# A graph-attention layer with experts: row sum by a ones column in V, a last quarter of the keys in full fp32, and part of an addition moved from GpSimd to VectorE

## The edit

V gets two more columns, ones and zeros, so that the product with the probabilities gives the row sum in column 256; the sums taken with the exponentials and GpSimd's `total` go. The last quarter of the keys (quarter 3, blocks 12 to 15 of V) is kept in fp32 and multiplied in one fp32 product for each block instead of three fp32r passes, so it needs no rests. VectorE does the last 512 of the 2048 columns of the addition that GpSimd did. The reciprocal is taken from the product's bank.

```diff
+    FULL_Q = QUADS - 1
+    SPLIT_T = FULL_Q * JQ
+    POOL_COLS = 3 * N // 4
...
-        v_hi = at("v_hi", LOW, [P, T, D], F32R)
-        v_lo = at("v_lo", LOW + 16 * K, [P, T, D], F32R)
+        v_hi = at("v_hi", LOW, [P, SPLIT_T, DX], F32R)
+        v_lo = at("v_lo", LOW + 13 * K, [P, SPLIT_T, DX], F32R)
+        v_full = at("v_full", LOW + 26 * K, [P, T - SPLIT_T, DX])
...
+        pt_full = at("pt_full", C + FULL_Q * BANK * 4, [P, BANK])
...
+            pool.memset(v_hi[:, :, D:D + 1].bitcast(F32), 1.0).then_inc(ones_col, 1)
+            pool.memset(v_full[:, :, D:D + 1], 1.0).then_inc(ones_col, 1)
+            pool.memset(v_hi[:, :, D + 1:DX].bitcast(F32), 0.0).then_inc(ones_col, 1)
+            pool.memset(v_full[:, :, D + 1:DX], 0.0).then_inc(ones_col, 1)
+            pool.memset(v_lo[:, :, D:DX].bitcast(F32), 0.0).then_inc(ones_col, 1)
...
-                    cols = slice(half * N // 2, (half + 1) * N // 2)
+                    cols = slice(half * N // 2, POOL_COLS if half else N // 2)
...
-                    total(2 * k + par - 2)
                     leaky(2 * k + par, par)
-            total(T - 2)
-            total(T - 1)
...
+                if half == 1:
+                    act.wait_ge(e_rest_ready, t + 1)
...
-                act.activation(probs[:, par, cols], z[:, par, cols], ACT.Exp, bias=neg_max[:, par:par + 1],
-                               accum_out=half_sums[:, bass.ds(t, 1), half]).then_inc(probs_ready, 1)
+                act.activation(probs[:, par, cols], z[:, par, cols], ACT.Exp, bias=neg_max[:, par:par + 1])\
+                    .then_inc(probs_ready, 1)
...
-                copy(pt_hi[:, q, :], turn_bank[q][:, :]).then_inc(pt_hi_ready, 1)
+                if q == FULL_Q:
+                    copy(pt_full[:, :], turn_bank[q][:, :]).then_inc(pt_full_ready, 1)
+                else:
+                    copy(pt_hi[:, q, :], turn_bank[q][:, :]).then_inc(pt_hi_ready, 1)
...
-                vec.wait_ge(sum_ready, t + 1)
-                vec.reciprocal(row_rcp[:, bass.ds(t, 1)], row_sum[:, bass.ds(t, 1)]).then_inc(rcp_ready, 1)
                 vec.wait_ge(attn_psum, t + 1)
+                vec.reciprocal(row_rcp[:, bass.ds(t, 1)], attn_bank[par][:, D:D + 1]).then_inc(rcp_ready, 1)
...
+            def leaky_rest(t, par):
+
+                vec.wait_ge(relu_ready, 3 * t + 3)
+                vec.tensor_tensor(z[:, par, POOL_COLS:N], z[:, par, POOL_COLS:N], relu_part[:, POOL_COLS:N], ALU.add)\
+                    .then_inc(e_rest_ready, 1)
...
+                if following and (not static or t > 0):
+                    leaky_rest(t + 1, 1 - par)
                 if here:
                     rest_turned(t, 2)
...
-                if here:
-                    rest_turned(t, 3)
                 if following:
                     rest_turned(t + 1, 0)
...
             for t in range(4, 8):
                 rest_value(t)
+            leaky_rest(0, 0)
             mask(2, 0, 1)
             for t in range(8, 12):
                 rest_value(t)
+            leaky_rest(1, 1)
             masked(2)
             spread_s2(2, 0)
...
+                    if q == FULL_Q:
+                        mm = pe.matmul(attn_bank[par][:, 0:DX], pt_full[:, cols], v_full[:, j, :],
+                                       start=False, stop=(block_j == T - 1))
+                        continue
                     passes = ((pt_hi, v_hi), (pt_hi, v_lo), (pt_lo, v_hi))
...
-                        mm = pe.matmul(attn_bank[par][:, 0:D], left[:, q, cols], right[:, block_j, :],
-                                       start=(block_j == 0 and n == 0), stop=(block_j == T - 1 and n == 2))
+                        mm = pe.matmul(attn_bank[par][:, 0:DX], left[:, q, cols], right[:, block_j, :],
+                                       start=(block_j == 0 and n == 0), stop=False)
...
-            pe.wait_ge(v_ready, T)
+            pe.wait_ge(v_ready, SPLIT_T)
+            pe.wait_ge(v_hi_ready, T)
+            pe.wait_ge(s1_ready, T)
+            pe.wait_ge(ones_col, 5)
```

More of the change, by code:

```diff
@@ L96, in graph_attention_experts @@
         neg_max = sb("neg_max", [P, 2])
-        half_sums = sb("half_sums", [P, T, 2])
-        row_sum = sb("row_sum", [P, T])
         row_rcp = sb("row_rcp", [P, T])
@@ L262, in graph_attention_experts @@
         e_max_ready = sem("e_max_ready"); e_ready = sem("e_ready"); probs_ready = sem("probs_ready")
-        sum_ready = sem("sum_ready")
+        e_rest_ready = sem("e_rest_ready"); ones_col = sem("ones_col"); pt_full_ready = sem("pt_full_ready")
         turned = sem("turned"); pt_hi_ready = sem("pt_hi_ready"); pt_lo_ready = sem("pt_lo_ready")
@@ L414, in _ @@
             pool.wait_ge(b2_lo, 1)
[L416 to L420, removed]
             def leaky(t, par):
@@ L606, in round_value @@
                 act.wait_ge(v_psum, t + 1)
-                copy(v_hi[:, t, :], value_bank[t % 4][:, 0:D]).then_inc(v_hi_ready, 1)
+                dst = v_hi[:, t, 0:D] if t < SPLIT_T else v_full[:, t - SPLIT_T, 0:D]
+                copy(dst, value_bank[t % 4][:, 0:D]).then_inc(v_hi_ready, 1)
             for t in range(0, 2):
@@ L874, in rest_turned @@
             def rest_turned(t, q):
-                vec.wait_ge(pt_hi_ready, 4 * t + q + 1)
+                vec.wait_ge(pt_hi_ready, FULL_Q * t + q + 1)
                 vec.tensor_tensor(pt_lo[:, q, :], turn_bank[q][:, :], pt_hi[:, q, :].bitcast(F32), ALU.subtract)\
@@ L917, in rest_value @@
                                   ALU.add, ALU.mult).then_inc(s1_ready, 1)
-                vec.tensor_tensor(v_lo[:, t, :], value_bank[t % 4][:, 0:D], v_hi[:, t, :].bitcast(F32),
-                                  ALU.subtract).then_inc(v_ready, 1)
+                if t < SPLIT_T:
+                    vec.tensor_tensor(v_lo[:, t, 0:D], value_bank[t % 4][:, 0:D], v_hi[:, t, 0:D].bitcast(F32),
+                                      ALU.subtract).then_inc(v_ready, 1)
             for t in range(2):
@@ L956, in _ @@
             inverse_root(2, EARLY_ROWS)
-            rest_turned(T - 1, 3)
             finish_rows(T - 2, 0)
@@ L1239, in turn @@
                 if not isinstance(t, int) or t > 0:
-                    pe.wait_ge(pt_lo_ready, 4 * t + q - 3)
+                    if q == FULL_Q:
+                        pe.wait_ge(pt_full_ready, t)
+                    else:
+                        pe.wait_ge(pt_lo_ready, FULL_Q * (t - 1) + q + 1)
                 for j in range(JQ):
@@ L1248, in attend @@
                     pe.wait_ge(x1_ready, t - 1)
-                pe.wait_ge(pt_lo_ready, 4 * t + q + 1)
+                if q == FULL_Q:
+                    pe.wait_ge(pt_full_ready, t + 1)
+                else:
+                    pe.wait_ge(pt_lo_ready, FULL_Q * t + q + 1)
                 for j in range(JQ):
```

## The program it belongs to

```python
# x: 2048 x 256, adj: 2048 x 2048, 8 experts, 2 chosen for each row
h = layernorm(x)
s1, s2 = (h @ W[:256]) @ a_w, (h @ W[256:]) @ a_w
e = s1[:, None] + s2[None, :] + a_b
e = where(e >= 0, e, 0.2 * e)               # leaky relu
e = where(adj > 0, e, -9e15)
x = x + softmax(e, axis=1) @ (h @ fc_w + fc_b)
x = x + experts(layernorm(x))               # gate, top 2 of 8, two layers
```

## Where the time went without the edit

| | us |
|---|---|
| time, median of 3 runs (lowest to highest) | 493.74 (493.23 to 495.0) |
| the profiled execution's span | 494.0 |
| busy in it: PE / DVE / ACT / POOL | 464.6 / 371.9 / 321.4 / 273.9 |

### One profiled run, no edit

How to read it: one execution, slowest core, us unless ns; L and a number is a source line. 1 busy time by engine, 2 the same in 40 slices (tenths; PEclk the granted TensorE clock), 3 DMA queues, 4 the chain that set the end, 5 groups by cost and what they waited for, 6 DMA issues and landing times.

```text
span 494.0 us, 11124 instructions
## 1 busy us (share of the span) xinstructions
PE 464.6 (94%) x3633; PEld 437.5 (89%) x3633; DVE 371.9 (75%) x644; ACT 321.4 (65%) x582; POOL 273.9 (55%) x246
## 2 busy tenths in 40 slices
PE   7699999999999999986999999999999999999991
PEld 7588899989898994976999999999999999999981
DVE  5968799999998773882787787887877777556670
ACT  1557788888888865011776666666666666679980
POOL 2308699999999800177235555555555544456222
PEclk9989999999999999998999999999999999999997
DMA  7406345463639009962112222212222222231100
GB/s 257 164 5 251 129 158 226 148 234 139 243 135 332 1 29 324 349 195 75 33 17 46 43 38 42 41 34 42 42 42 40 42 32 34 33 44 30 16 3 2
DMA packets 28402, 50.53 MB, mean 102 GB/s; under 512 B 3618, under 2 KB 23028, under 8 KB 26324
## 3 DMA queue, kind: packets, MB, share of 16 engines
q1 hardware_dynamic: 20884, 40.83, 23.5%
q0 software_dynamic: 7488, 9.32, 11.3%
HBM read 41.74 MB, written 9.31 MB: 103 GB/s over the span
## 4 chain that ended last, share of the span: by engine, by line
PE 49%; DMA 1%; DVE 1%; issue 1%; POOLq 0%; ACT 0%; POOL 0%; DVEq 0%; ACTq 0%
PE bank L1409 22%; PE bank L1371 18%; PE bank L1388 5%; PE bank L1354 2%; PE bank L1414 2%; DMA out<-y_sb,add_now 1%; DMA x_rows<-xn_dram,gather_now 1%; POOLq L65 0%; DVE h_lo L1127 0%; DVE w_lo L1102 0%; DVE w_lo L1082 0%; DVE h_hi L1125 0%; ACT w_hi L521 0%; POOL x_rows L470 0%; ACT y_sb L731 0%
## 5 line engine op out<-in xcount | busy, mean ns | idle before, releaser
L486 POOL DMA_INDIRECT out<-y_sb,add_now x39 | 71.2, 1827 | 108.9 <-ACT y_sb L731 89.4
L433 POOL TENSOR_TENSOR z<-z,relu_part 128x1024 f32<-128x1024 f32 x32 | 106.5, 3348 | 2.8 <-ACT relu_part L547 2.5
L721 ACT ACTIVATE h_full<-bank,b_cols 128x256 f32<-128x256 f32 (+1 forms) x184 | 69.5, 444 | 50.4 <-DVE h_lo L1127 48.2
L521 ACT ACTIVATE w_hi<-w_sb 128x1024 fp32r x76 | 78.1, 1058 | 15.4 <-PE bank L1371 13.7
L1409 PE MATMUL bank<-w_hi,h_hi 128*128 128x256 f32 x304 | 86.6, 285 | 0.9 <-DVE w_lo L1102 0.9
L1409 PE MATMUL bank<-w_lo,h_hi 128*128 128x256 f32 x304 | 86.0, 283 | 0.0
L1409 PE MATMUL bank<-w_hi,h_lo 128*128 128x256 f32 x304 | 85.9, 283 | 0.0
L1255 PE MATMUL bank<-v_hi,pt_hi 128*128 128x256 f32 x256 | 77.9, 304 | 4.5 <-DVE pt_lo L876 2.7
L1371 PE MATMUL bank<-xt_hi,w_hi 128*128 128x256 f32 x256 | 74.6, 291 | 0.0
L1371 PE MATMUL bank<-xt_hi,w_lo 128*128 128x256 f32 x256 | 73.1, 286 | 0.0
L1371 PE MATMUL bank<-xt_lo,w_hi 128*128 128x256 f32 x256 | 73.1, 285 | 0.0
(11 more groups left out here) (197 smaller groups left out, 1072.1 us busy)
## 6 DMA issues: line engine op xcount, KB each, us to landing
adj_sb<-adj SPq DMA_DIRECT2D x16, 1024.0 KB, 4.8
w_sb<-L_ffn_W SPq DMA_DIRECT2D x16, 512.0 KB, 5.6
w_sb<-L_ffn_W SPq DMA_DIRECT2D x8, 1024.0 KB, 11.9
x_sb<-x SPq DMA_DIRECT2D x4, 512.0 KB, 5.3
out<-x_sb SPq DMA_DIRECT2D x4, 512.0 KB, 6.5
xn_dram<-xn SPq DMA_DIRECT2D x4, 512.0 KB, 5.3
x_rows<-xn_dram,gather_now POOLq DMA_INDIRECT x39, 2.9
out<-y_sb,add_now POOLq DMA_INDIRECT x39, 3.9
```

Source lines behind the costliest of these rows:

```text
L433: pool.tensor_tensor(z[:, par, cols], z[:, par, cols], relu_part[:, cols], ALU.add)\
L486: pool.indirect_dma_start(out=out, out_offset=bass.IndirectOffsetOnAxis(ap=add_now[:, par, h:h + 1], axis=0), in_=y_sb[:, par, h, :], in_o ...
L521: return act.activation(dst, src, ACT.Copy)
L721: act.activation(h_full[:, b % 2, i * n:(i + 1) * n], h_bank[k][:, i * n:(i + 1) * n], ACT.Relu, bias=b1_cols[:, bass.ds(e * FB + m * b + ...
```

## Forecast, written ahead of the run

PE was to become the attention stage's bound: 7.85 us a tile, 126 us in all, with some 1 us of waits and 0.3 us late reciprocal about 126.5 us instead of 127.7; kernel 492.6 us, range 488.5 to 497.0.

## Timing with the edit

The edit cost 0.59% of the run time.

The changed kernel took 497.32 us (median of 12 runs, 496.32 to 498.24), the kernel before 494.5 us beside it (12 runs): a ratio of 1.0059, with a 95% interval of 1.0045 to 1.0073. It is slower by 2.8 us. The profiled execution has a span of 495.7 us.

What follows compares the result with a forecast made beforehand.

Steps and rivals of the forecast that it cites:

- GpSimd is the bound before: Middle of the attention stage: GpSimd's row sum recurs after 8.32 us, 1.17 us row sum plus 6.80 us addition, without gap.
- GpSimd falls to about 5.5 us a tile: Attention stage: GpSimd loses the row sum and a quarter of the leaky-relu addition, leaving about 5.5 us a tile.
- VectorE stays under 8 us and stops being pressed, because its pass that makes z shortens when GpSimd is idle: Attention tile: VectorE swaps a 0.64 us split for a similar addition; its 2.97 us pass ran at 2.28 beside idle GpSimd.
- PE gets dearer by 0.3 to 0.4 us a tile: Attention's last quarter: four full products a tile, estimated 0.45 us each, against 0.36 us for three split passes.
- PE needs 7.85 us a tile: Attention stage: PE's four quarters, 7.5 to 7.6 us, plus the dearer full products make 7.85 us a tile, 126 us in all.
- PE becomes the bound: Attention stage: with GpSimd and VectorE relieved, PE sets the pace; the stage takes about 126.5 us instead of 127.7.
- The way to a slower result that was named: Attention tile: full products cost 0.47 us or more and VectorE's in-order queue delays PE 0.4 us: 8.4 us, kernel 499 us.
- the dear products: Slower case, PE in the attention stage: each full fp32 product costs 0.47 us or more instead of the estimated 0.45 us.

## Review

### Why the prediction was wrong

The main cause of the slower result: in the changed kernel VectorE's mask pass (line 866, adj turned into the mask in place) begins about 0.9 us into GpSimd's addition of 1024 columns, in every tile of the steady stretch, and takes 2.57 us instead of 1.46. VectorE's fixed order then takes 8.57 us a tile, where a tile took 8.32 us before, and PE stands still until VectorE's rests arrive. With GpSimd's addition cut to a few columns the mask pass took 1.22 us, a tile 7.82 us and the kernel 489.28 us; with only the mask pass moved ahead of that addition, all work kept, a tile took 8.03 us and the kernel 491.67 us.

The Trainium skill, "SBUF — State Buffer", section "Who interferes with whom", says that VectorE and GpSimd share one pair of ports, and that, of two operations that both need it, the one that issues first keeps it for its whole length while the other fully waits. The trace agrees within 0.14 us: the mask pass began at 132.80, GpSimd's addition ended at 134.30, and the pass's own 1.22 us later is 135.52, against a measured end of 135.38 us.

The same holding-up was already in the kernel before. Two lines of its timeline:

```profile
127.50 4.46 POOL L433 TENSOR_TENSOR z<-z,relu_part 128x1024 f32<-128x1024 f32 x1
...
131.59 1.46 DVE L861 TENSOR_SCALAR adj_sb<-adj_sb 128x2048 f32<-128x2048 f32 x1
```

An addition of 1024 columns took 4.46 us here, when it began inside VectorE's pass that makes z (`spread_s2`, 126.75 to 129.69 us), and 2.41 us after the change, when it began first. The mask pass began 0.37 us before that addition ended (131.96) and paid 0.24 us over the 1.22; the row sum, from 131.92 to 133.09, ended with the mask pass (133.05).

Point by point:

- "GpSimd is the bound before" was half right: its tile of 8.32 us had no gap. But some 3 us of it were waits for VectorE that look like work, estimated from these rows: about 1 us of the row sum and about 2 us of the 6.80 us of addition (4.46 against 2.41).
- "GpSimd falls to about 5.5 us a tile" was right in direction; its operations now take 4.7 us (0.19, 0.51, 2.41 and 1.58), and it waits. But the 1.17 us of the row sum and all 6.80 us of the addition were read as work. With the sum removed and the whole addition left on GpSimd, the tile fell by only 0.19 us (8.13 against 8.32), and the next small operation took 1.17 us in its place.
- "VectorE stays under 8 us and stops being pressed, because its pass that makes z shortens when GpSimd is idle" is the step that failed. That pass did fall, from 2.97 to 2.28 us. What the step left out is where VectorE's other long pass would fall. Before, the mask pass met only the end of GpSimd's addition and paid 0.24 us over its 1.22, and the row sum waited behind it; after, it began 0.9 us into an addition and paid 1.35. VectorE's tile came to 8.57 us, not under 8; without those 1.35 us it would be about 7.2 us, an estimate from these rows. The removed row sum had been the place that the mask pass fell into. The 2.28 us, too, were read too simply: in the kernel before, two such passes (at 48.33 and 60.56 us) began while GpSimd was idle, but additions began 0.61 and 0.31 us behind them and took 3.92 and 4.23 us. What counted was which of the two began first.
- "PE gets dearer by 0.3 to 0.4 us a tile" was right: the quarter with full products takes 2.19 us against 1.88 us for the others, 0.31 us more. "PE needs 7.85 us a tile" was right as well: 7.82 us with GpSimd's addition cut to a few columns, where PE was busy throughout.
- "PE becomes the bound" failed with the step on VectorE: PE lost about 0.75 us in each tile (8.57 against 7.82), of which 0.49 us shows as a wait for VectorE. With the last quarter split again, which makes PE cheaper and VectorE dearer, the kernel took 505.02 us.
- The way to a slower result that was named, VectorE's order holding PE up, is near to what came (a tile of 8.4 us and 499 us were named, 8.57 us and 497.32 us measured), but the dear products it also asked for (0.47 us each, 0.44 us a tile more) did not come (0.31 us a tile more), and the collision was not seen.

The rows add up. VectorE began to finish the second row tile 0.57 us earlier than before (72.42 against 72.99 us), took 85.54 us for the next ten tiles where it took 83.06, about 0.25 us more for each, and lost another 0.54 us in the last four. So the last row tile came 2.45 us later than before, of 2.8 us that the kernel lost. In the last tiles PE has the dearer quarter, and the reciprocal stands behind the last product; how the 0.54 us splits between them was not tested.

The change as a whole does pay once the order is right: with the mask pass moved, it is 0.6% faster than the kernel before. What each of its parts is worth in that order was not tested.

### What to carry to other kernels

Before work is taken from GpSimd, list VectorE's long passes and see what GpSimd does beside each of them: a small operation that lasts a microsecond is likely waiting for a pass of VectorE, and taking it out moves the next one under that pass. When one engine is released by the other at the same point of each round, as GpSimd's addition here starts about 1.6 us after VectorE's pass that makes z ends, a collision recurs in every round, and moving one statement in VectorE's order can be worth more than the work that was moved.

### What was unexpected in the hardware

The same pass over 2048 columns took 1.22 us when nothing of GpSimd was under way at its start, 1.46 to 1.52 us when it began about 0.4 us before an addition of GpSimd ended, and 2.57 us when it began 0.9 us into one. The pass that makes z went from 2.28 us to between 2.94 and 3.48 us in the same manner. It goes both ways: an addition of 8 columns on GpSimd took 0.20 us alone and 1.86 us when it began inside a pass of VectorE.
